# A graph network's second norm: its full-precision rows on ScalarE, and one turn moved

## What was changed

ScalarE now forms `xn` of the second norm (`norm_whole`: relu of x2 times rstd plus shift, all four tiles, behind the four tiles of `nat_hi`). VectorE's `norm_row` is gone; its low part becomes a plain difference, since `xn` already has the relu. The turns of row 0's first state move from behind the first group of four matmuls of bank 0 to behind the second group, between the two banks.

```diff
-                            if (j, i) == (0, HILO):
+                            if (j, i) == (1, HIHI):
                                 turn_first(0)
...
+            def norm_whole(k):
+
+                s = k - 2
+                for t in range(T):
+                    act.activation(xn[s][:, t, :], x2[s][:, t, :], ACT.Relu, bias=shift[:, s, t:t + 1],
+                                   scale=rstd[:, k, t:t + 1]).then_inc(xn_ready, 1)
+
...
                     norm_second(3, 0)
                     norm_second(3, 1)
+                    norm_whole(3)
                     split_weight(W5)
                     split_weight(U5)
...
             norm_second(2, 0)
             norm_second(2, 1)
+            norm_whole(2)
             first_state(0)
             split_weight(W4)
...
-            def norm_row(k, t):
-
-                dve.tensor_scalar(xn[k - 2][:, t, :], x2[k - 2][:, t, :], meanvar[:, k, t, 0:1],
-                                  rstd[:, k, t:t + 1], ALU.subtract, ALU.mult).then_inc(xn_ready, 1)
-
...
-                    dve.scalar_tensor_tensor(out=nat_lo[s][:, t, :], in0=xn[s][:, t, :], scalar=0.0,
-                                             in1=nat_hi[s][:, t, :].bitcast(F32), op0=ALU.max,
-                                             op1=ALU.subtract).then_inc(nat_lo_ready, 1)
+                    dve.tensor_tensor(nat_lo[s][:, t, :], xn[s][:, t, :], nat_hi[s][:, t, :].bitcast(F32),
+                                      ALU.subtract).then_inc(nat_lo_ready, 1)
...
                         norm_shift(3, b)
-                        for t in range(b * HALF, (b + 1) * HALF):
-                            norm_row(3, t)
...
             norm_shift(2, 0)
-            norm_row(2, 0)
             norm_eps(2, 1)
-            norm_row(2, 1)
             split_mixed(1, 1)
             norm_shift(2, 1)
-            norm_row(2, 2)
-            norm_row(2, 3)
             norm_rest(2, 0)
             norm_rest(2, 1)
```

## What the kernel has to compute

```python
h = relu(layernorm(x))                       # first norm
x = x + (adj @ h) @ weight + bias            # layer 0
h = relu(layernorm(x))                       # second norm: where the change acts
h0 = h
for _ in range(3):                           # layer 1, a gated network, adj 512 x 512
    a = adj @ h
    z = sigmoid(a @ W3 + h @ U3 + bz)
    r = sigmoid(a @ W4 + h @ U3 + br)
    hv = tanh(a @ W5 + (r * h) @ U5 + bv)
    h = (1 - z) * h + z * hv
x = x + h
```

## The kernel as it stood

| what | value |
|---|---|
| median of 3 runs | 152.68 us |
| the profiled execution's own time | 152.87 us |
| its span, first to last instruction | 151.3 us (cores: 150.4 to 151.3) |
| PE (TensorE matmul) busy | 143.7 us, 95% of the span |
| DVE (VectorE) busy | 108.4 us, 72% |
| ACT (ScalarE) busy | 76.0 us, 50% |
| POOL (GpSimd) busy | 30.1 us, 20% |
| granted TensorE clock, mean | 0.995 to 1.000 on the eight cores |

### One profiled run, no edit

One profiled execution on the slowest core, in us unless ns is written; L12 is line 12 of the kernel. 1 busy time (PEld: TensorE's weight loads), 2 busy tenths in 40 slices (PEclk: granted clock), 3 DMA queues, 4 the chain that ended last, 5 costly groups with the idle time before them and its releaser, 6 DMA issues.

```text
span 151.3 us, 2561 instructions; the slowest of 8 cores (150.4 to 151.3 us)
## 1 busy us (share of the span) xinstructions
PE 143.7 (95%) x670; PEld 117.9 (78%) x670; DVE 108.4 (72%) x225; ACT 76.0 (50%) x138; POOL 30.1 (20%) x48
## 2 busy tenths in 40 slices
PE   4979999999999999999999999999999999999980
PEld 5866989888887888788888888887888878888980
DVE  0798989889498995968669768189491694464883
ACT  3283336665599532954248543467344483133640
POOL 1129959439000050000500005000032000000000
PEclk9999999999999999999999999999999999999999
DMA  4999201800300012110221101211003110030003
GB/s 120 217 261 325 87 4 10 119 12 2 69 6 0 0 39 71 47 46 9 57 60 47 45 5 35 65 51 52 10 16 80 48 49 20 0 139 6 0 0 139
DMA packets 8990, 8.96 MB, mean 59 GB/s; under 512 B 2064, under 2 KB 6288, under 8 KB 8976
## 3 DMA queue, kind: packets, MB, share of 16 engines
q1 hardware_dynamic: 8032, 7.48, 17.4%
q0 software_dynamic: 944, 1.31, 5.1%
HBM read 4.59 MB, written 1.05 MB: 37 GB/s over the span
## 4 chain that ended last, share of the span: by engine, by line
PE 90%; DMA 4%; issue 1%; ACT 1%; DVE 1%; SPq 1%; DVEq 0%; ACTq 0%
PE ps_a L337 26%; PE ps_z L347 8%; PE ps_z L346 8%; PE ps_z L348 8%; PE ps_v L347 7%; PE ps_v L346 7%; PE ps_v L348 7%; DMA staging<-adj_t 4%; PE ps_r L347 4%; PE ps_r L337 4%; PE ps_r L346 4%; PE ps_r L348 4%; PE ps_z L361 2%; PE ps_v L361 2%; PE ps_z L376 1%
## 5 line engine op out<-in xcount | busy, mean ns | idle before, releaser
L317 POOL DMA_DIRECT2D staging<-staging x16 | 8.0, 507 | 68.6 <-DVE staging L772 68.6
L570 ACT ACTIVATE a_hi<-ps_a 128x512 fp32r<-128x512 f32 x14 | 8.3, 597 | 18.5 <-PE ps_a L337 18.5
L735 DVE TENSOR_TENSOR a_lo<-ps_a,a_hi 128x512 fp32r<-128x512 f32 x14 | 9.4, 687 | 9.3 <-ACT a_hi L570 9.3
L337 PE MATMUL ps_a<-adj_hi,nat_hi 128*128 128x512 f32 x56 | 16.0, 399 | 0.0
L337 PE MATMUL ps_a<-adj_lo,nat_hi 128*128 128x512 f32 x56 | 15.6, 397 | 0.0
L337 PE MATMUL ps_a<-adj_hi,nat_lo 128*128 128x512 f32 x56 | 15.5, 396 | 0.0
L798 DVE TENSOR_TENSOR r<-ps_r,hu 128x512 f32<-128x512 f32 x12 | 8.3, 692 | 9.8 <-PE ps_r L348 9.7
L604 ACT ACTIVATE r<-r,gate_bias 128x512 f32<-128x512 f32 x12 | 8.4, 722 | 11.5 <-DVE r L798 11.5
L822 DVE TENSOR_TENSOR v<-v,z 128x512 f32<-128x512 f32 x10 | 6.9, 692 | 9.3 <-ACT v L632 9.3
L337 PEld LDWEIGHTS ps_a<-adj_hi,nat_hi 128*128 128x128 f32 x56 | 10.4, 188 | 2.8 <-issue 0.5
L337 PEld LDWEIGHTS ps_a<-adj_hi,nat_lo 128*128 128x128 f32 x56 | 10.5, 188 | 2.5
(11 more groups left out here) (109 smaller groups left out, 341.6 us busy)
## 6 DMA issues: line engine op xcount, KB each, us to landing
staging<-staging SPq DMA_DIRECT2D x48, 32.0 KB, 1.9
xs<-x SPq DMA_DIRECT2D x4, 256.0 KB, 5.1
staging<-adj_t SPq DMA_DIRECT2D x4, 256.0 KB, 6.8
outs<-xs SPq DMA_DIRECT2D x32, 32.0 KB, 1.9
w_sum<-gate_weights SPq DMA_DIRECT2D x3, 256.0 KB, 7.9
w_sum<-gate_weights POOLq DMA_DIRECT2D x3, 256.0 KB, 4.5
w_sum<-u_weights SPq DMA_DIRECT2D x2, 256.0 KB, 8.1
staging<-staging POOLq DMA_DIRECT2D x16, 32.0 KB, 1.8
```

The costliest lines, as they stand in the source:

```text
L317: pool.dma_start(landed_square(e, (e + 2) % G), state_square(e, (e + 2) % G)).then_inc(opposite_moved[c], 16)
L337: return pe.matmul(mix_bank[q][j][:], rows[s][:, k, tile(j)], columns[:, k, :], start=start, stop=stop, skip_group_check=True)
L570: act.activation(to, sums, ACT.Copy).then_inc(a_hi_ready, 1)
L735: dve.tensor_tensor(to, sums, high.bitcast(F32), ALU.subtract).then_inc(a_lo_ready, 1)
```

## Timing with the edit

Slower: a run takes 2.5% more time than it did.

The changed kernel takes 156.64 us (median of 4 runs, 156.21 to 156.83) against 152.67 us of the kernel before (4 runs, 152.64 to 152.77). The ratio is 1.0252, 95% interval 1.0235 to 1.0269: 4.0 us slower. The profiled execution took 156.59 us, with a span of 155.1 us on its slowest core.

What follows compares the result with a forecast made beforehand. The prediction took TensorE to bound the kernel where the change acts. Waits of 1.0 us at the first turn and 2.2 us at the second, 3.2 us, less 0.1 for an earlier shift, gave 155.8 us, range 154.8 to 157.0.

Steps and rivals of the forecast that it cites:

- That VectorE's saved work buys nothing: Both stretches holding the turns: TensorE is busy all 4.00 us, so saving VectorE eight `xn` tiles gains nothing by itself.
- First turn, a wait of 1.0 us: Row 0's turn: `xn` complete near 29.8 us, TensorE there near 28.8 to 28.9, so it stands still about 1.0 us.
- The four tiles, put at 2.2 us: First turn: ScalarE's four `xn` tiles behind the fourth `nat_hi`, ended at 27.67 us, take an estimated 2.2 us.
- TensorE reaches the turn later than I put it: First turn, now four matmuls later: about 1.0 us after its old start of 27.91, reached near 28.8 to 28.9 us.
- the 0.1 us taken off for an earlier shift: Ahead of the shift: fewer VectorE instructions may give 0.1 us back.
- Second turn, a further wait of 2.2 us: Row 1's turn: `nat_hi` ends near 40.3, four `xn` tiles add 2.1 us to 42.4; TensorE waits about 2.2 us more.
- TensorE's arrival, 39.28 plus 1.0: Second turn: everything 1.0 us later, so TensorE reaches it near 40.2 us instead of 39.28.
- That nothing behind gives it back, and the reset gate's chain stays hidden under TensorE's products: Behind the second turn: TensorE has no idle time to absorb the delay; W3 and W5 products hide the later chain.
- The sum, 3.1 us: Whole kernel: 1.0 + 2.2 = 3.2 us for the two turns, less 0.1 for the earlier shift.
- The range: Whole kernel's time: 154.8 to 157.0 us around the predicted 155.8 us.

## Review

### Why the prediction was right, and the term it lacked

The main cause of the slower kernel (156.64 us against 152.67): TensorE, which had been busy without a gap in this part, stands still at both turns of the first states until ScalarE has formed all four `xn` tiles, behind four `nat_hi` tiles. This costs 0.73 us at the first turn and 2.12 us at the second. Behind the second, some cores run about 3 us at 1.2 GHz instead of 2.4 GHz, 1.6 us more, and the slowest core sets the time. "Cores at full clock" are below those with a mean clock of at least 0.995.

- **That VectorE's saved work buys nothing: right.** VectorE was busy 2.96 and 3.13 us of the 4.00 us stretches, TensorE all of it. VectorE lost 2.4 us of work, and no stage behind the start of slot 0 became shorter by more than 0.1 us. The Trainium skill, page "Perfetto Trace Analysis", section "Optimizing Scalar/DVE Operations", says that moving some work to ScalarE may make sense if VectorE is saturated. Here it was not (72% busy before), and the move bought nothing; no run here shows the other case.
- **First turn, a wait of 1.0 us: right mechanism, somewhat large.** The stage that holds it, from the first matmul of slot 0 (row 0's first step) to the first product of the state with U3, grew by 0.73 us. With row 0's `xn` put back on VectorE it shrank again from 7.47 to 6.74 us. The four tiles, put at 2.2 us, took 2.07 us. And TensorE reaches the turn later than I put it: in that kernel, where nothing is waited for, the turn starts 2.12 us behind the first matmul, where I had 1.9 us. No run shows the 0.1 us taken off for an earlier shift: slot 0 begins as early in kernels in which VectorE forms row 0's `xn` (26.38 and 26.44 us) as in the changed one (26.40 us, medians of the cores).
- **Second turn, a further wait of 2.2 us: right.** It is 2.12 us. (TensorE's arrival, 39.28 plus 1.0, is 40.28 and not 40.2; the prediction's own terms give 2.1 us.) The eight ScalarE tiles in a row behind the copy of `hu` took 37.53 to 41.57 us. With the turn moved behind the twelve W3 products, and ScalarE's work unchanged, the kernel took 153.93 us: where TensorE asks for the tiles is the cost, not ScalarE's load.
- **That nothing behind gives it back, and the reset gate's chain stays hidden under TensorE's products: right for this kernel, but by luck.** Slot 0 behind the turn kept its length at full clock (9.33 and 9.30 us), and so did the other slots (102.6 and 102.5 us). But the chain hides only because of the second wait. It runs from the first state's low part over VectorE's statistics of row 1, GpSimd's `rstd` and the transfer of W5 to the reset gate. With row 1's `xn` back on VectorE there is no second wait, and this chain stops TensorE at the products with W5 and U5: the kernel took 153.99 us, and the cores at full clock span 1.3 us more than before, where the first wait alone is 0.7. Moving the first turn alone, with all `xn` on VectorE, makes their spans 1.0 us longer in this way (150.8 to 151.8; the kernel took 154.0 us).
- **The sum, 3.1 us: too small, since the clock was no term of it.** On cores at full clock the spans grew by 2.8 us (150.7 to 153.5, medians), close to the sum, and as much as the two stages together. The other 1.2 us of the measured 4.0 come from the slowest core: a slow stretch adds 1.6 us to its span, while in the kernel before the slowest core lay only 0.4 us over the median (151.3 and 150.9). The granted clock was 0.50 behind the 2.0 us wait on 2 of 8 cores, and 12 of 32 core spans had a mean clock of 0.990 or less, with at least one such core in each of the four executions. With 18 idle transposes in that wait, the turn started at the same time and no core of eight slowed down behind it. The range held the time by luck: its upper end left room for a cost that the prediction did not name.

What stays open: why one core slows down after the same 2.0 us wait and another doesn't. Cores 1 and 5 of one execution show the same two waits at the turns, and no run here tells them apart.

### What to carry to other kernels

When a producer moves to an engine with idle time, ask when the consumer on the bound engine needs the last tile, and what stands ahead of it in the new engine's queue. Average load says nothing of it: ScalarE was busy half of the span, yet eight tiles in a row came 2.1 us late. Price a stall of TensorE as the wait plus what a lower clock behind it may cost, on the slowest of all cores; a consumer moved behind independent work can hide the wait, but follow what its result releases (here a weight transfer through GpSimd) before calling the move free.

### What the runs showed of the hardware

- A wait of 2.0 us brought TensorE's granted clock to 0.50 for about 3 us on some cores (2 of 8 in the changed kernel, 3 with row 0's `xn` on VectorE, 4 with the first turn at its old place) and left others at 1.00. In the two kernels without the second wait (row 1's `xn` on VectorE, or its turn behind the W3 products), 2 and 4 of 80 core spans had a mean clock of 0.990 or less; in the kernel before beside them it was 6 of 152. The same 2.1 us filled with transposes kept slot 0 at full clock on all eight cores.
- Over the profiled executions of all eight kernels (64 cores), TensorE's waits of 0.9 us and more in the first 60 us, after it had begun, sort themselves so: none of those of 0.9 to 1.7 us was followed by a lower clock, 9 of the 24 of 1.97 to 1.99 us were, and all four longer ones (2.3, 2.3, 2.5 and 3.5 us; three of them behind a transfer ahead of slot 0). The 1.9 us at the start, before TensorE had done anything, were not followed by one on any core.
- Four ScalarE instructions of 128x256 with a scale and a bias from memory take 2.07 us in a row, with float32 output as with the rounded one. The Trainium skill, page "ScalarE: Activation LUTs", section "What ACT_TABLE_LOAD costs", has 280 ns + 0.833 ns per element with a bias pointer, 93 ns more for another pointer, and 93 ns of overlap between neighbours. An estimate from that page is 0.586 + 3 x 0.493 = 2.07 us, and the trace agrees.
- A transfer that adds into the weights took 4.29 us between GpSimd's issue and ScalarE's use. Its issue stood in GpSimd's order behind `rstd`, which waited for VectorE's statistics, and these stood behind `h_lo`. With the first turn moved alone, `rstd` started 0.94 us later behind slot 0's first matmul on core 4 (34.35 less 26.39 us, against 33.70 less 26.68), and TensorE lost 1.0 us at the W5 and U5 products, some 9 to 12 us further on.
